# A decoder layer on eight cores: one value block and half of another issued later around the seam of two loops

### Which function is being tuned?

```python
x = _layernorm(x + self_attention(x))                 # 4 x 512 tokens of 256, 16 heads of 16, relative positions
x = _layernorm(x + _L0_xattn_ref(x, ctx_1024, ...))   # 16 heads of 64 over 1024 context tokens
x = _layernorm(x + mixture_of_experts(x))             # 8 experts, 2 per token, and a shared one

# in _L0_xattn_ref:
lat = layer_norm(latents, ln_lat_g, ln_lat_b)
ctx = layer_norm(context, ln_ctx_g, ln_ctx_b)
q = lat @ Wq
k, v = jnp.split(ctx @ Wkv, 2, axis=-1)
k = apply_rope(k, cos, sin)
attn = jax.nn.softmax(jnp.clip(q @ k.T * 64 ** -0.5, -11, 11))
out = (attn @ v) @ Wo + bo
```

### What was edited?

Value block 11 is issued two steps later in the self loop (steps 35 and 36 for 33 and 34), and value block 12, which had steps 35 and 36, moves behind the loop: its first half ahead of the second projection of the self attention and its second half behind it, where block 13 was split before. Block 13 is now whole behind block 12. The second half of block 15 moves from ahead of key unit 10 to between the first cross queries and the first cross scores, and the first scores wait for 15 finished value blocks, not 16. On ACT the copy of block 12 stands behind the last copy of the loop, and the copy of block 15 behind the copy of the first queries. No arithmetic, bank or transfer is different.

```diff
--- before.py
+++ after.py
@@ -312,7 +312,7 @@
         return steps
 
     STEPS = plan(keys={2: (0, 1), 3: (4, 5), 4: (8, 9), 5: (12, 13), 6: (16, 17), 7: (19, 20), 8: (27, 28), 9: (31, 32)},
-                 values={4: (2, 3), 5: (6, 7), 6: (10, 11), 7: (14, 15), 8: (21, 22), 9: (25, 26), 10: (29, 30), 11: (33, 34), 12: (35, 36)})
+                 values={4: (2, 3), 5: (6, 7), 6: (10, 11), 7: (14, 15), 8: (21, 22), 9: (25, 26), 10: (29, 30), 11: (35, 36)})
 
     SPLIT_STEPS = {0: 0, 1: 1, 4: 2, 8: 3, 12: 4, 16: 5, 20: 6, 23: 7, 31: 8, 35: 9}
 
@@ -846,15 +846,17 @@
             mm.then_inc(q2_mm, 1)
 
 
-        values(13, (0,))
+        values(12, (0,))
         project_self(1)
-        values(13, (1,))
+        values(12, (1,))
+        values(13)
         values(14)
-        values(15)
+        values(15, (0,))
         keys(10)
         turn_tokens()
         keys(11)
         queries(0)
+        values(15, (1,))
 
         def scores_cross(d):
             p, j = divmod(d, JS)
@@ -866,7 +868,7 @@
             if d:
                 pe.wait_ge(exp2_done, 2 * d)
             else:
-                pe.wait_ge(vv_done, PIECES)
+                pe.wait_ge(vv_done, PIECES - 1)
 
             for products in (((k_hi, 0), (k_lo, 0)), ((k_hi, 1),)):
                 if j == 0 and len(products) == 1:
@@ -1201,17 +1203,18 @@
 
         take_output(1)
         pieces(STEPS.get(SELF_STEPS - 1, ()))
+        values(12)
         root(0)
         values(13)
         root(1)
         values(14)
-        values(15)
         act.wait_ge(lat_mm, 1)
         act.wait_ge(vec_in, 16)
         for c in range(KC):
             act.activation(lat_t[:, c, :], ps[:, MISC, c * NQ:(c + 1) * NQ], ACT.Identity, bias=gains[:, 1, c:c + 1],
                            scale=gains[:, 0, c:c + 1]).then_inc(latt_done, 1)
         high_queries(0)
+        values(15)
 
         def take_sums(p):
```

### What does the profiler show before the change?

The page is one execution under the profiler, slowest core; times in us unless marked ns, Lnnn a source line. Parts: engine busy times, 40 slices in busy tenths (PEclk is TensorE's granted clock), DMA queues, the critical chain, the costliest instruction groups (busy, mean ns, idle before and its releaser), DMA issues.

```text
span 242.8 us, 6289 instructions; the slowest of 8 cores (237.9 to 242.8 us)
## 1 busy us (share of the span) xinstructions
PE 221.1 (91%) x2508; PEld 169.9 (70%) x2510; DVE 157.8 (65%) x306; ACT 125.9 (52%) x248; POOL 77.7 (32%) x93
## 2 busy tenths in 40 slices
PE   6599995999997899999889999999999999999980
PEld 6368784988886668877677777677776775877760
DVE  3181952677778986623739947969887487546754
ACT  2124655898897975641436356545446441014871
POOL 6045235432473450451126726133880000000000
PEclk9979999799999999999999999999999999999997
DMA  5899978887989770400000000050599600003001
GB/s 135 218 370 160 200 167 255 246 191 224 266 197 342 216 238 12 159 16 0 0 3 3 3 3 3 3 175 16 134 152 172 140 3 3 0 1 111 0 0 43
DMA packets 17350, 27.78 MB, mean 114 GB/s; under 512 B 1733, under 2 KB 12746, under 8 KB 17066
## 3 DMA queue, kind: packets, MB, share of 16 engines
q1 hardware_dynamic: 15402, 23.72, 34.4%
q0 software_dynamic: 1488, 2.88, 7.6%
q10 hardware_dynamic: 432, 0.79, 1.2%
HBM read 22.14 MB, written 6.56 MB: 118 GB/s over the span
## 4 chain that ended last, share of the span: by engine, by line
PE 67%; DMA 12%; DVE 8%; ACT 5%; issue 4%; SPq 2%; DVEq 0%; ACTq 0%
PE ps L899 12%; PE ps L880 11%; DMA scratch_r<-r_sb 7%; PE ps L683 5%; PE ps L741 4%; PE ps L706 4%; DMA xT<-in_xT 4%; PE ps L928 3%; PE ps L844 3%; PE ps L912 3%; PE ps L653 3%; PE ps L624 2%; PE ps L982 2%; PE ps L755 2%; PE ps L998 2%
## 5 line engine op out<-in xcount | busy, mean ns | idle before, releaser
L1233 ACT ACTIVATE probs<-ps 128x1024 f32<-128x1024 f32 x32 | 31.0, 1022 | 25.0 <-PE ps L880 25.0
L1480 DVE TENSOR_SCALAR probs<-probs 128x1024 f32<-128x1024 f32 x32 | 25.2, 797 | 15.9 <-ACT probs L1233 15.9
L538 POOL TENSOR_TENSOR key<-rot_a,rot_b 128x256 f32<-128x256 f32 x16 | 14.3, 891 | 55.6 <-DVE rot_b L1350 55.4
L899 PE MATMUL ps<-probs,val 128*32 128x256 f32 x512 | 30.9, 382 | 0.5 <-DVE probs L1480 0.5
L553 POOL TENSOR_TENSOR k_l<-key,k_h 128x512 fp32r<-128x512 f32 x16 | 21.9, 1370 | 18.9 <-ACT k_h L1115 18.9
L1367 DVE CUSTOM_DVE_ANT_0 sc<-ps,bias 128x512 f32<-128x512 f32 x32 | 21.5, 682 | 7.8 <-DMA bias<-scratch_r 5.2
L880 PE MATMUL ps<-q,k_h 32*128 32x256 f32 x512 | 25.1, 290 | 0.8 <-ACT q L1200 0.7
L1138 ACT ACTIVATE probs<-sc,neg_max 128x512 f32<-128x512 f32 x32 | 23.3, 728 | 3.7 <-PE ps L741 2.6
L880 PEld LDWEIGHTS ps<-q,k_h 32*128 32x128 f32 x512 | 19.0, 185 | 6.5 <-issue 5.3
L899 PEld LDWEIGHTS ps<-probs,val 128*32 128x32 f32 x512 | 15.0, 109 | 11.2 <-DVE probs L1480 0.9
L741 PE MATMUL ps<-ident,probs 128*128 128x128 f32 x128 | 19.6, 276 | 3.0 <-DVE probs_t L1375 2.5
(11 more groups left out here) (182 smaller groups left out, 466.4 us busy)
## 6 DMA issues: line engine op xcount, KB each, us to landing
scratch_r<-r_sb SPq DMA_DIRECT2D x12, 384.0 KB, 4.3
bias<-scratch_r SPq DMA_DIRECT2D x8, 384.0 KB, 4.5
bias<-scratch_r SPq DMA_DIRECT2D x8, 256.0 KB, 4.0
kst<-k_hl SPq DMA_DIRECT2D x12, 128.0 KB, 5.8
moe_up<-in_upT POOLq DMA_DIRECT2D x4, 352.0 KB, 9.3
ctx_in<-in_ctx SPq DMA_DIRECT2D x4, 256.0 KB, 10.7
stage<-in_xWkv SPq DMA_DIRECT2D x2, 512.0 KB, 9.1
trig<-in_trig SPq DMA_DIRECT2D x4, 256.0 KB, 5.9
```

Of the source, the lines that this page charges most:

```text
L899: mm = pe.matmul(ps[h * XR:(h + 1) * XR, XO_BANK, part * NQ:(part + 1) * NQ], val[:, 2 * j + kk_, o:o + XR], probs_2[:, (2 * d + h // 2) % ...
L1233: act.activation(probs_2[:, b % PROBS], ps[:, 2 * a:2 * a + 2, :], ACT.Exp, scale=XD ** -0.5).then_inc(exp2_done, 1)
L1480: dve.tensor_scalar(probs_2[:, b % PROBS], probs_2[:, b % PROBS], CLIP_HI, CLIP_LO, ALU.min, ALU.max).then_inc(clip_done, 1)
```

### What were the times without the change?

| | before |
|---|---|
| device time, median of 3 runs | 245.75 us (244.43 to 258.37) |
| the profiled execution, time | 244.57 us |
| the profiled execution, span of its slowest core (core 0) | 242.8 us |
| spans of the 8 cores | 237.9 to 242.8 us |
| granted TensorE clock of the 8 cores | 0.981 to 0.989 |
| PE busy | 221.1 us (91%) |
| DVE, ACT, POOL busy | 157.8, 125.9, 77.7 us |

### What was predicted before the run?

The prediction took the chain of waits through PE, nearly always busy, then normalisation on DVE and ACT, then PE again as the bound; -0.1 + 0.0 + 0.05 summed to about 0 us, giving 245.2 us, range 243.7 to 247.0.

### Faster or slower?

New time over old: 1.0075, so slower.

The changed kernel is slower by three quarters of a per cent: ratio to the kernel before 1.0075, 95% interval 1.0044 to 1.0107 (the fastest of 21 runs of each were 245.16 us after and 244.43 us before). On 245.6 us, the median of the runs of before that are compared, that is 1.8 us.

The account below looks back on a forecast made before the run.

Parts of the forecast that it names:

- the removal opens gaps between the last transposes: Self loop's end: 1.4 us of matmuls leave steps 33 and 34, bringing the last weighing forward by about 0.1 us at most.
- half-blocks only change places between waits that stay: Whole change: 1.4 us of idle time opened at the loop's end, as much filled later; sum about 0 us.
- The half block more ahead of the turn of the tokens: Between the loops: 0.69 us of PE work fits the 0.73 us wait for the second normalisation; tokens turned on time, 0.0 us.
- The last half of block 15 between queries and scores: Before the first cross scores: 0.69 us fills PE's 0.68 us wait for the queries' copy, some 0.05 us late at most.
- The strongest way to the slower side: Between the loops: ACT's copies of blocks 12 and 13 delay normalisation, scores start late; 1.9 us more, 247.1 us.
- within 2%: Whole kernel: time changes by no more than 2% either way, chance 0.96; faster or slower by over 2%, 0.02 each.
- The forecast of no change: Whole kernel: terms sum to about 0 us, so 245.2 us, between the fastest and the median run of before.

### Why was the prediction wrong?

The main cause of the measured 0.75% is TensorE's clock, which falls to half on some cores. The change takes two half value blocks (0.7 us each) out of the last transposes of the self loop, where they filled the time in which TensorE waits for ScalarE's copies. The two gaps that remain, 0.77 and 0.66 us within 2.2 us, let the granted clock fall from 2.4 to 1.2 GHz on about half of the cores, right when a run of dense matmuls begins. Such a core is about 1.4 or 2.9 us late at the first exponential of the cross attention: from ScalarE's third copy of transposed probabilities from the loop's end to that exponential it takes 23.1 to 23.3 or 24.6 us for 21.7. The time of the kernel is that of its slowest core. Over four profiles with both gaps (the changed kernel twice, only its move of blocks 11 and 12, and the kernel before with block 11 left out) 13 of 26 cores that had their full clock until there fell. Over four profiles with one of the two gaps or none it was 0 of 32.

This agrees with the Trainium skill, page "TensorE: Matmul & The Clock Gate", section "A second HAM failure mode: psum-queue depth-cycling", which tells of a kernel in which TensorE idled in small pieces between groups of matmuls often enough for its clock to go back and forth between its two levels, at a throughput cost. The traces agree as to the small pieces: none here is longer than 0.77 us, and the clock went 1.00, 0.50, 1.00. Here it is one fall and not one per iteration.

Point by point:

- The forecast that the removal opens gaps between the last transposes and brings next to nothing forward (0.1 us at most) held. On a core that kept its clock the transposes stayed at a period of 1.4 us. With the six matmuls left out altogether, the stretch to the first cross exponential took 21.69 us for 21.71.
- The step that failed is the next one. The forecast treated the opened idle time as free ("half-blocks only change places between waits that stay") and so summed to about 0 us. That is right for the schedule and wrong for the clock. It should have been a term of its own: about half of the cores, 1.4 or 2.9 us each. The profile before showed clock 1.00 in this place on all eight cores, with TensorE busy 2.92 to 3.00 of 3 us (104 to 107 us); with the gaps it was busy 1.96 of 3 us on a core that fell. The forecast lowered the busy time and kept the clock.
- The half block more ahead of the turn of the tokens was hidden, as forecast, but not where the forecast put it, so this term was right for another reason than the one given. The forecast let it fill the 0.73 us in which TensorE waits for the second normalisation, and that wait is 0.73 to 0.76 us on the eight cores before and still 0.69 to 0.73 us on the full-clock cores after. Most of the half block replaced another wait, of 0.37 us in its row, for ScalarE's copy of block 13, which the forecast left out. Behind that wait a value matmul began 0.76 us after the one ahead of it, where its neighbours follow in 0.23 us. The wait of 0.73 us did have room: with yet another half block there (blocks 11 and 12 moved, block 15 undivided) it is gone, and the cores that kept their clock took 21.71 to 21.72 us.
- The last half of block 15 between queries and scores fits its wait of 0.68 us, as forecast: moved there alone it gave a ratio of 0.999 (0.988 to 1.010), and the stretch to the first cross exponential took 21.71 to 21.72 us.
- The strongest way to the slower side was given as 247.1 us, by ScalarE's copies of blocks 12 and 13 delaying the normalisation and by late scores. The time is near that (1.0075 times 245.6 us is 247.4 us), but not for that reason: from the end of the second projection to the first logarithm of the normalisation it is 1.31 us after and 1.29 us before on cores that kept their clock. The copy of block 12 is on the chain and costs 0.02 us.
- The verdict "within 2%" held. The forecast of no change did not: the kernel is slower, clear of the interval (1.0044 to 1.0107), and 247.4 us lies above the range of 243.7 to 247.0 us.

That the fall is caused by the gaps is shown from both sides: filling them with matmuls whose result is thrown away takes it away (0 of 8 cores, mean clock of the full-clock cores 0.9862, ratio 0.9982), and opening them in the kernel before by leaving block 11 out, with nothing moved, brings it (6 of 8 cores, mean clock 0.9825, against 0.9865 before and 0.9814 in the changed kernel). What a fall costs a core is shown too. That the fall makes up the whole 0.75% is argued from sizes and not shown. For it speaks that the full-clock cores of the changed kernel are 0.9 us longer on average (standard error 0.25 us) where the falls of its profiles make an estimated 1.0 us. Against it stands that the ratio with block 11 left out was 1.0019 (0.9973 to 1.0065), below 1.0075 with no fewer falls in its profile. The intervals of the experiments are as wide as the effect, and the full-clock cores reach this place anywhere between 99.6 and 107 us in their spans. What stays open is why in one execution some cores fall and others with the same two gaps do not.

### What carries over to other kernels?

In this kernel work in a wait of TensorE had two uses: it got done, and it kept the clock up. Before taking filler out of a wait that stays, look at TensorE's busy share there and at what follows; if dense matmuls follow, count the cost of half clock on them for a share of the cores, or put other work, even useless work, into the gaps. And look at every core: in each of the four profiles with both gaps the slowest full-clock core is one that fell, and the page of another core may show nothing.

### What was not expected of the hardware?

- Two idle pieces of 0.77 and 0.66 us (0.62 us in one kernel) within 2.2 us brought the granted clock to 0.50 on 13 of 26 cores; the first alone brought it down on none of 8, and a single one of 1.44 us in another place, ahead of the turn of the tokens and with dense work on both sides, on none of 8 either. So the length of the longest idle piece doesn't order these cases.
- Once down, the clock stayed at 0.50 while PE was busy 3.00 of 3 us in two stretches running, so the gaps are paid for by the work behind them: eight matmuls of 1.15 us took 1.83 us. The Trainium skill, page "TensorE: Matmul & The Clock Gate", section "Part 1: The HAM clock gate (the "warmup" mystery)", says that the array's clock is gated by how busy the array has been lately, and that it is the array's alone. The traces agree: in the changed kernel a 128x512 copy by ScalarE took 0.58 us on core 4 while TensorE was at half clock (at 111.65 us) and 0.58 to 0.59 us on core 3 at full clock.
- Adding 1.4 us of TensorE work in the right place lengthened the way to the first cross exponential on no core (21.70 to 21.71 us), and taking 1.4 us away lengthened it on six of eight (23.1 to 24.6 us for 21.7).
